# DLRM tower on one core: other tiles' work moved into TensorE's waits for rows, and another opening

### What does this kernel compute?

```python
e = jnp.stack([tbl_0[ids[:, 0]], ..., tbl_25[ids[:, 25]]], axis=1)        # 512 x 26 x 128
all_vecs = jnp.concatenate([dense_proj[:, None, :], e], axis=1)            # 512 x 27 x 128
interactions = jnp.einsum('bnd,bmd->bnm', all_vecs, all_vecs)
rows, cols = np.triu_indices(27, k=1)
z = jnp.concatenate([dense_proj, interactions[:, rows, cols]], axis=1)
h = jnp.concatenate([z, r_dense_proj], axis=1)                             # 512 x 607
h = jnp.maximum(h @ W_top1 + b_top1, 0.0)                                  # 607 -> 512
h = jnp.maximum(h @ W_top2 + b_top2, 0.0)                                  # 512 -> 256
y = h @ W_top3                                                             # 256 -> 1
```

### What was edited?

Five things are changed. In `PROGRAM`, `gram[0]` moves ahead of the second rows step of tile 2, the later rows steps move among the `gram` steps, `three[0]` stands directly behind `two[0]`, and `two[1]` stands ahead of the last rows step of tile 3, with one step of `one[2]` behind it; the clearing of two PSUM banks goes from the start of VectorE's program to the step `last`, 0, and tile 2's store is issued ahead of tile 1's fetch. The ids of the first chunk are compared in PSUM, before they are copied. The first two tables are loaded, rounded and subtracted in parts of 2 and 6 chunks, not 4 and 4. The load of the fifth table waits until the fourth has landed. The warm-up has 4 and 3 matmuls of 512 columns in place of 9 and 8 of 128.

```diff
--- before.py
+++ after.py
@@ -22,7 +22,7 @@
 HALF = CH // 2
 KT = 3
 RAWS = 5
-WARM = (9, 8)
+WARM = (4, 3)
 F32 = mybir.dt.float32
 F32R = mybir.dt.float32r
 I32 = mybir.dt.int32
@@ -43,6 +43,7 @@
 
 
 EARLY = 2
+PARTS = [slice(0, EARLY), slice(EARLY, CH)]
 SPREAD_BANKS = [5, 4]
 
 
@@ -86,10 +87,10 @@
     one = {t: [("one", t, u) for u in range(UC)] for t in range(TILES)}
     two = {t: [("two", t)] for t in range(TILES)}
     three = {t: [("three", t)] for t in range(TILES)}
-    steps += [("last", 0, range(CH))] + rows[2][:1] + [("lastout", 0), ("last", 1, range(HALF))] + rows[2][1:2]
-    steps += gram[0] + [("last", 1, range(HALF, CH))] + rows[2][2:3] + [("lastout", 1), ("add",)]
-    steps += gram[1][:3] + rows[2][3:] + gram[1][3:] + gram[2] + rows[3][:1] + one[0] + rows[3][1:2] + two[0]
-    steps += one[1][:-1] + rows[3][2:3] + one[1][-1:] + three[0] + rows[3][3:] + two[1] + gram[3] + one[2]
+    steps += [("last", 0, range(CH))] + rows[2][:1] + [("lastout", 0), ("last", 1, range(HALF))] + gram[0]
+    steps += [("last", 1, range(HALF, CH))] + rows[2][1:2] + [("lastout", 1), ("add",)] + gram[1][:2] + rows[2][2:3]
+    steps += gram[1][2:] + rows[2][3:] + gram[2] + rows[3][:1] + one[0] + rows[3][1:2] + two[0] + three[0] + one[1]
+    steps += rows[3][2:3] + two[1] + rows[3][3:] + one[2][:1] + gram[3] + one[2][1:]
     steps += three[1] + [("lead", 3)] + two[2] + three[2] + one[3] + two[3] + three[3]
     return steps
 
@@ -102,6 +103,11 @@
 ROW_ENGINE = ["act" if PROGRAM.index(s) < OH_END or n % 2 else "dve" for n, s in enumerate(ROWS)]
 
 
+def hot_done(i, c, s=1):
+
+    return CH * i + c + (s if (i, c) == (0, 0) else 1) + 1
+
+
 def high_done(n, half=1):
 
     return 2 * half + n + 1 if n < 2 else n + 3
@@ -117,7 +123,7 @@
 
 def last_hot_done(h, c):
 
-    return CH * (NP - 1 + h) + c + 1
+    return hot_done(NP - 1 + h, c)
 
 
 def late(t):
@@ -211,7 +217,7 @@
         ids_round = sem("ids_round")
         ids_spread = sem("ids_spread")
         hot_id_set = sem("hot_id_set")
-        first_half_in = [sem(f"first_half_in{s}") for s in range(2)]
+        first_part_in = [sem(f"first_part_in{s}") for s in range(2)]
         hot_id_in = [sem(f"hot_id_in{i}") for i in range(2)]
         raw_in = [sem(f"raw_in{i}") for i in range(RAWS)]
         w1_in = sem("w1_in")
@@ -278,7 +284,7 @@
         def _(sp):
             def load_hot_id(i):
                 if i >= 2:
-                    sp.wait_ge(hot_set, CH * (i - 1))
+                    sp.wait_ge(hot_set, hot_done(i - 2, CH - 1))
                 sp.dma_start(hot_id[:, i % 2], hot_ids[i].partition_broadcast(P)).then_inc(hot_id_in[i % 2], 16)
 
             def load_raw(n):
@@ -288,11 +294,13 @@
 
             sp.dma_start(idx[:], ids).then_inc(ids_in, 16)
             sp.dma_start(ids_i[32:33, :], hot_ids[0:1, BATCH:]).then_inc(first_ids_in[1], 16)
-            sp.dma_start(raw[:, 1, 0:HALF], hot_tables[1][:, 0:HALF]).then_inc(first_half_in[1], 16)
-            sp.dma_start(raw[:, 1, HALF:], hot_tables[1][:, HALF:]).then_inc(raw_in[1], 16)
+            sp.dma_start(raw[:, 1, PARTS[0]], hot_tables[1][:, PARTS[0]]).then_inc(first_part_in[1], 16)
+            sp.dma_start(raw[:, 1, PARTS[1]], hot_tables[1][:, PARTS[1]]).then_inc(raw_in[1], 16)
             load_hot_id(1)
             load_raw(2)
             load_raw(3)
+
+            sp.wait_ge(raw_in[3], 16)
             load_raw(4)
             sp.dma_start(dT[:], dense).then_inc(dense_in, 16)
             sp.dma_start(w1d_sb[:], w1[:, KT:KT + 2, :]).then_inc(w1d_in, 16)
@@ -310,8 +318,8 @@
             save(sp, 0, range(QUAD))
             fetch(sp, 0, BLOCKS)
             save(sp, 1, range(QUAD))
+            save(sp, 2, range(QUAD))
             fetch(sp, 1, BLOCKS)
-            save(sp, 2, range(QUAD))
             fetch(sp, 2, BLOCKS)
             save(sp, 3, range(TWO))
             fetch(sp, 3, BLOCKS[::2])
@@ -421,6 +429,30 @@
                 dve.tensor_tensor(low[:, 1, s, part], raw[:, n % RAWS, part], high[:, 1, s, part].bitcast(F32),
                                   ALU.subtract).then_inc(low_set, 1)
 
+            def low_part(i, h, s):
+                n, part = 2 * i + s, PARTS[h] if i == 0 else slice(HALF * h, HALF * (h + 1))
+                dve.wait_ge(high_set, high_done(n, h))
+                dve.tensor_tensor(low[:, i % 2, s, part], raw[:, n % RAWS, part], high[:, i % 2, s, part].bitcast(F32),
+                                  ALU.subtract).then_inc(low_set, 1)
+
...
             def low_half(i, h):
                 part = slice(HALF * h, HALF * (h + 1))
                 for s in range(2):
@@ -436,17 +468,19 @@
                 for s in range(2):
                     dve.wait_ge(first_ids_in[s], 16)
                     copy(ids_r[32 * s:32 * s + 1, s, :], ids_i[32 * s:32 * s + 1, :]).then_inc(ids_round, 1)
-                for n in GRAM_BANKS[1:]:
-                    dve.memset(bank[n][:], 0.0).then_inc(gram_cleared, 1)
-                dve.wait_ge(ids_spread, 2)
-                copy(hot_id[:, 0, 1, :], bank[SPREAD_BANKS[1]][:].rearrange("p t b -> p (t b)")).then_inc(hot_id_set, 1)
+                dve.wait_ge(ids_spread, 1)
+                dve.tensor_scalar(hot[:, 0, 0, :], bank[SPREAD_BANKS[0]][:].rearrange("p t b -> p (t b)"), row[:, 0:1],
+                                  None, ALU.is_equal).then_inc(hot_set, 1)
+                dve.wait_ge(hot_id_set, 1)
+                dve.tensor_scalar(hot[:, 0, 1, :], hot_id[:, 0, 1, :], row[:, 0:1], None, ALU.is_equal).then_inc(hot_set, 1)
+                low_part(0, 0, 0)
                 dve.wait_ge(hot_id_set, 2)
-                for c in range(EARLY):
-                    first_hot(c)
-                low_half(0, 0)
+                first_hot(1)
+                low_part(0, 0, 1)
                 for c in range(EARLY, HALF):
                     first_hot(c)
-                low_half(0, 1)
+                for s in range(2):
+                    low_part(0, 1, s)
                 for c in range(HALF, CH):
                     first_hot(c)
 
@@ -466,7 +500,11 @@
                 if kind == "hot":
                     hot_half(*at)
                 if kind == "low":
-                    low_half(*at)
+                    for s in range(2):
+                        low_part(*at, s)
+                if kind == "last" and at[0] == 0:
+                    for n in GRAM_BANKS[1:]:
+                        dve.memset(bank[n][:], 0.0).then_inc(gram_cleared, 1)
                 if kind == "lasthot":
                     last_hot(*at)
                 if kind == "lastlow":
@@ -504,13 +542,17 @@
                     copy(high[:, i % 2, s], raw[:, n % RAWS]).then_inc(high_set, 1)
 
             def start():
-                act.wait_ge(ids_spread, 1)
-                copy(hot_id[:, 0, 0, :], bank[SPREAD_BANKS[0]][:].rearrange("p t b -> p (t b)")).then_inc(hot_id_set, 1)
                 for h in range(2):
-                    part = slice(HALF * h, HALF * (h + 1))
                     for s in range(2):
-                        act.wait_ge(first_half_in[s] if h == 0 else raw_in[s], 16)
-                        copy(high[:, 0, s, part], raw[:, s, part]).then_inc(high_set, 1)
+                        if h == 0:
+
+                            act.wait_ge(ids_spread, 2)
+                            if s == 1:
+                                act.wait_ge(hot_set, hot_done(0, 0, 0))
+                            copy(hot_id[:, 0, 1 - s, :], bank[SPREAD_BANKS[1 - s]][:].rearrange("p t b -> p (t b)")
+                                 ).then_inc(hot_id_set, 1)
+                        act.wait_ge(first_part_in[s] if h == 0 else raw_in[s], 16)
+                        copy(high[:, 0, s, PARTS[h]], raw[:, s, PARTS[h]]).then_inc(high_set, 1)
 
             def empty_pair(i):
                 act.wait_ge(hot_used, CH * (i + 1))
@@ -521,8 +563,8 @@
                 return nc.scalar.activation(o, i, ACT.Relu, bias=bias)
 
             act.dma_start(ids_i[0:1, :], hot_ids[0:1, 0:BATCH]).then_inc(first_ids_in[0], 16)
-            act.dma_start(raw[:, 0, 0:HALF], hot_tables[0][:, 0:HALF]).then_inc(first_half_in[0], 16)
-            act.dma_start(raw[:, 0, HALF:], hot_tables[0][:, HALF:]).then_inc(raw_in[0], 16)
+            act.dma_start(raw[:, 0, PARTS[0]], hot_tables[0][:, PARTS[0]]).then_inc(first_part_in[0], 16)
+            act.dma_start(raw[:, 0, PARTS[1]], hot_tables[0][:, PARTS[1]]).then_inc(raw_in[0], 16)
             for step in PROGRAM:
                 kind, at = step[0], step[1:]
                 if kind == "start":
@@ -558,13 +600,13 @@
                 chunks = range(HALF * h, HALF * (h + 1))
                 order = [(c, part, s) for c in chunks for part in (high, low) for s in range(2)]
                 if i == 0 and h == 0:
-                    order = ([(c, part, s) for part in (high, low) for c in range(EARLY) for s in range(2)]
-                             + order[4 * EARLY:])
```

(33 more changed lines are left out.)

### Where does the old version spend its time?

One profiled execution on the slowest core, in us unless ns is written; L12 is line 12 of the kernel. 1 busy time (PEld: TensorE's weight loads), 2 busy tenths in 40 slices (PEclk: granted clock), 3 DMA queues, 4 the chain that ended last, 5 costly groups with the idle time before them and its releaser, 6 DMA issues.

```text
span 100.8 us, 2441 instructions
## 1 busy us (share of the span) xinstructions
PE 94.4 (94%) x1005; PEld 84.5 (84%) x1005; DVE 66.5 (66%) x123; ACT 41.4 (41%) x56; POOL 59.3 (59%) x66
## 2 busy tenths in 40 slices
PE   5999999999999999999988999999996699999991
PEld 5978888888888888888877998999995699998981
DVE  5899999999999999999971328232121424242231
ACT  1690714097399497393952422441411012200200
POOL 5777777777777777777787777777777000000000
PEclk9999999999999999999999999999999999999999
DMA  1999999959949949995121244572562300331000
GB/s 31 217 380 390 385 385 351 360 129 280 377 91 276 402 104 244 394 375 165 44 52 52 57 141 130 121 202 74 131 191 74 86 0 7 106 90 32 7 0 0
DMA packets 8783, 17.46 MB, mean 173 GB/s; under 512 B 4318, under 2 KB 4450, under 8 KB 8772
## 3 DMA queue, kind: packets, MB, share of 16 engines
q1 hardware_dynamic: 6298, 12.70, 38.2%
q0 software_dynamic: 1856, 3.80, 13.6%
q10 hardware_dynamic: 618, 0.80, 2.6%
HBM read 15.74 MB, written 1.55 MB: 172 GB/s over the span
## 4 chain that ended last, share of the span: by engine, by line
POOL 56%; PE 18%; issue 18%; DMA 4%; POOLq 1%; DVE 1%
POOL vecs L339 56%; PE bank_ps L678 5%; PE bank_ps L645 5%; PE bank_ps L624 3%; DMA vecs<-tbl,idx 3%; PE bank_ps L650 2%; DMA idx<-ids 2%; PE bank_ps L691 1%; POOLq L168 1%; DVE h2T L454 1%; PE bank_ps L602 1%; DVE ids_y L459 0%
## 5 line engine op out<-in xcount | busy, mean ns | idle before, releaser
L339 POOL DMA_INDIRECT vecs<-tbl,idx x58 | 58.0, 999 | 18.0 <-issue 17.4
L569 PE MATMUL bank_ps<-hot,high 128*128 128x512 f32 x80 | 26.1, 411 | 0.1
L569 PE MATMUL bank_ps<-hot,low 128*128 128x512 f32 x80 | 25.5, 403 | 0.0
L496 ACT ACTIVATE XT<-bank_ps 128x512 f32<-128x512 f32 (+2 forms) x25 | 19.6, 903 | 10.9 <-PE bank_ps L602 9.3
L403 DVE TENSOR_SCALAR hot<-hot_id,row 128x1024 fp32r<-128x1024 int32 x32 | 22.3, 756 | 0.0
L496 ACT ACTIVATE high<-raw 128x1024 fp32r<-128x1024 f32 (+1 forms) x14 | 13.2, 945 | 16.0 <-DMA raw<-hot_tables 12.6
L569 PEld LDWEIGHTS bank_ps<-hot,low 128*128 128x128 f32 x80 | 15.6, 195 | 3.4
L569 PEld LDWEIGHTS bank_ps<-hot,high 128*128 128x128 f32 x80 | 15.4, 198 | 3.5 <-DVE hot L433 0.3
L624 PEld LDWEIGHTS bank_ps<-XT 128*54 128x54 f32 x512 | 13.2, 130 | 0.6 <-issue 0.5
L624 PE MATMUL bank_ps<-XT 128*54 128x54 f32 x512 | 13.7, 214 | 0.0
L645 PE MATMUL bank_ps<-Z,w_sb 128*128 128x128 f32 x96 | 12.8, 275 | 0.0
(11 more groups left out here) (38 smaller groups left out, 71.5 us busy)
## 6 DMA issues: line engine op xcount, KB each, us to landing
raw<-hot_tables SPq DMA_DIRECT2D x10, 512.0 KB, 7.1
hot_id<-hot_ids SPq DMA_DIRECT2D x5, 512.0 KB, 4.5
scratch<-GT SPq DMA_DIRECT2D x14, 94.5 KB
vecs<-tbl,idx POOLq DMA_INDIRECT x58, 4.0
w_sb<-w SPq DMA_DIRECT2D x1, 768.0 KB, 7.0
Z<-scratch SPq DMA_DIRECT2D x14, 39.0 KB
raw<-hot_tables ACTq DMA_DIRECT2D x2, 256.0 KB, 4.2
raw<-hot_tables SPq DMA_DIRECT2D x2, 256.0 KB, 4.6
```

The source lines that it names most:

```text
L339: pool.indirect_dma_start(vecs[:, t % 2, slot - BASE, :], None, tables[f], bass.IndirectOffsetOnAxis(ap=idx[:, t, f:f + 1], axis=0),).then ...
L496: return nc.scalar.activation(o, i, ACT.Copy)
L569: mm = nc.tensor.matmul(bank[PAIR_BANKS[i % 2][s]][:].rearrange("p t b -> p (t b)"), part[:, i % 2, s, c, :], hot[:, c, s, :], start=c == ...
```

### How long did it take before?

| | |
|---|---|
| time, median of 3 (us) | 103.35 (103.15 to 103.69) |
| time of the profiled execution (us) | 102.78 |
| its span (us) | 100.8 |
| TensorE matmul busy | 94.4 us, 94% |
| VectorE / ScalarE busy | 66.5 / 41.4 us |
| GpSimd busy | 59.3 us, of which 58 gathers 58.0 |
| mean granted TensorE clock | 1.00 |

### What happened to the run time?

New time over old: 1.0415, so slower.

The changed kernel takes 107.62 us (median of 4, 106.99 to 108.89) against 103.25 us: ratio 1.0415, 95% interval 1.0358 to 1.0472. It is 4% slower where 1.3 us less were forecast.

A forecast was written before the change was run, and what follows sets the result against it. Until about 80 us it took TensorE's own matmuls and GpSimd's gathers as the bound; reaching the last rows at 80.5 instead of 79.9, with 1.8 to 1.9 us less behind, made 1.3 us less: 102.0 us, range 101.2 to 103.1.

The forecast's parts named there:

- its gain off the end of the chain: Behind the last gathers' landing: `two[1]` (1.8 us) moves ahead of the last rows, floor from 100.8 to about 99.0 us.
- a side risk: Fifth table's load: holding it back might starve the pair stage by two microseconds; the gain is gone, time 104.0 us.
- The opening gives 0.3 us.: Start of the kernel: denser warm-up and moved clearings, against chunk 2's late low product; matmuls run steadily only 0.3 us earlier.
- much of the gain lost again in front of tile 3's second rows step: Tile 3's second rows step: its gathers land near 71, so much of the start's 0.3 us is lost again.
- nothing in the change speeds them up: GpSimd's last three of 58 gathers: issued up to 77.16, landing at 79.8, not made faster by the change.
- `two[1]` ahead of the last rows takes 1.9 us from the end, and TensorE fills its two waits.: End of the kernel: 1.8 to 1.9 us less behind the last rows; waits of 0.87 and 0.78 fill with work.
- The first and third were foreseen: VectorE's bank clearing (1.03) before `gram[0]`, about even with a 0.7 wait gone; `three[0]` waits 0.8 us for relus.
- Tile 1's Z behind tile 2's store may come late.: Tile 1's Z, fetched behind tile 2's store: if as late as two microseconds, the gain is gone, time 104.0 us.

### Why was the prediction wrong?

The prediction forecast 102.0 us and the changed kernel took 107.62. It read its gain off the end of the chain and took the load held back for a side risk, at two microseconds. That is the step that failed: the hold was the main cause, and in this kernel it cost 3.4 us.

**The main cause: the held load.** The change makes the fifth table's load, and every load behind it on its queue, wait until the fourth has landed. It was named as a risk only, with a price of two microseconds of starvation and 104.0 us. With that one wait taken out of the changed kernel the time is 104.24 us in place of 107.62: 3.4 of the 4.4 us lost. The path runs in three steps. (1) From 11 to 13 us DMA moves 82 GB/s, where the kernel before moved 382. (2) The loads behind, in the order of their queue, land late; the sixth table, issued at 13.80 (before 13.44), is rounded at 22.76 in place of 19.94. (3) ScalarE's copies out of PSUM stand behind that rounding, and TensorE stands 3.0 us in front of the third pair. Moving 512 KB of a load not yet wanted from ahead of the sixth table to behind it, with the wait kept, brought the table 1.06 us earlier and the time to 104.76 us, while the fifth table was rounded 0.3 us later: it is the queue that matters. What could have been read before: ScalarE idled 3.4 us for that very table in the profile of the kernel before, and the three copies behind its rounding, which the third pair needs, ended at 23.73, just when that pair's matmuls began.

**The hold alone costs less.** Put alone into the kernel before, the same wait makes it 104.20 us, a ratio of 1.0087 (1.0049 to 1.0125): 0.9 us. All the rest of the change without the hold costs 0.9 us too, and both together 4.4, so 2.6 us come only where they meet. Three things are seen of this. With the hold alone the sixth table is rounded at 21.72 and not at 22.76; DMA moved 352 GB/s there from 14 to 20 us, and 304 in the changed kernel, which is 0.29 MB less or, by an estimate at 350 GB/s, 0.8 us. Why it moved less isn't shown. The waits for rows of the kernel before take up 1.1 us of the delay (2.3 us of them before, 1.2 with the hold alone), and the new order has none left. And the clock fell in four of nine executions, in the changed kernel in all four.

**A second cost of the same gap: TensorE's clock.** After TensorE had stood 3.0 us in two waits, the granted clock was 0.56 from 26.5 to 30.2 us, the low level of 1.2 GHz for most of it, and the third pair took 9.0 us against 7.4 of a later one: 1.6 us, which the prediction had no term for. It isn't certain to come. With the hold alone in the kernel before, TensorE stood 1.4 us and kept 1.00 in the profile, but four of nine executions had a mean clock of 0.982 to 0.984; of two nearly equal kernels without the hold, both with 2.2 us of waiting, the profile of one kept 1.00 and that of the other fell to 0.50. The Trainium skill, page "TensorE: Matmul & The Clock Gate", part on the HAM clock gate, says that the gate knows two levels, 1.2 and 2.4 GHz, and goes by how busy TensorE has lately been; the profiles agree with the two levels (0.50 for some microseconds behind waits, 1.00 behind steady work), and show that not every such wait is followed by the low one.

**"The opening gives 0.3 us."** For TensorE's own start that was too little, and for the kernel it gave no gain: the kernel before with the new opening alone took 104.97 us (four executions, 103.35 to 105.62, too scattered for an interval). TensorE was 0.6 us early at the end of the first pair. Its matmuls were fast earlier: at 6.12 us three took 1.03 us, where four at 7.87 took 1.91 us before. The denser warm-up is the likely reason; it wasn't tried alone. The prediction saw much of the gain lost again in front of tile 3's second rows step; no wait stands there. But GpSimd's gathers became late. The prediction said that nothing in the change speeds them up, and did not ask what could slow them down. Gathers of the kernel before, and of the changed one without the hold:

```profile
5.03 1.50 DVE L433 TENSOR_SCALAR hot<-hot_id,row 128x1024 fp32r<-128x1024 int32 x2
...
5.67 1.02 POOL L339 DMA_INDIRECT vecs<-tbl,idx  x1 [0.30 <-issue]
...
8.26 1.01 POOL L339 DMA_INDIRECT vecs<-tbl,idx  x1 [0.30 <-issue]
...
26.51 1.02 POOL L339 DMA_INDIRECT vecs<-tbl,idx  x1 [0.30 <-issue]
```

```profile
5.67 1.66 POOL L345 DMA_INDIRECT vecs<-tbl,idx  x1 [0.30 <-issue]
...
6.45 1.41 DVE L463 TENSOR_SCALAR hot<-hot_id,row 128x1024 fp32r<-128x1024 int32 x2
...
8.98 1.43 POOL L345 DMA_INDIRECT vecs<-tbl,idx  x1 [0.30 <-issue]
9.51 2.74 DVE L463 TENSOR_SCALAR hot<-hot_id,row 128x1024 fp32r<-128x1024 int32 x4
...
27.82 1.02 POOL L345 DMA_INDIRECT vecs<-tbl,idx  x1 [0.31 <-issue]
```

The third gather takes 1.66 in place of 1.02 us and the fifth 1.43 in place of 1.01. GpSimd issues one gather behind the other, so the delay stays: the 19th, the last line of either fence, is issued 1.3 us late, and the last at 78.56 in place of 77.16. The 19th also takes 5.3 us from issue to landing in place of 4.3, for a reason that isn't shown. Without the hold TensorE then waits 2.2 us for it, where its landing had been 0.4 us early. This wait leaves the changed kernel without the hold at 104.24 us, a ratio of 1.0087 (1.0054 to 1.0120) to the kernel before. With the hold it doesn't show, as TensorE is later still. So the 3.35 us lost in front of the third pair and the 1.6 in it, less the 2.4 that this wait costs where there is no hold, leave 2.6 us between the two profiled spans (104.8 and 102.2); the medians are 3.4 apart.

**Why the gathers are longer** is read from the traces and not settled. In nine traces 22 gathers start 0.19 to 0.55 us ahead of VectorE's first comparison behind a subtraction, and all 22 are long, 1.1 to 1.5 us; of the 491 others (each kernel's first left out) 32 are over 1.05 us. The opening brings two such meetings before 15 us, where the kernel before had none. The times also move with no change in the opening. Where the first table came late and VectorE with it, the third gather took 0.94 us, and the fourth to sixth 1.21, 1.39 and 2.09; in the kernel before with the new order alone, where it came late too, the third took 1.26 and the fifth 1.20. But with the table in time the third gather, the longest, is 0.78 us ahead and so outside that distance, and the run that was to shift the gathers against VectorE shifted both. The Trainium skill, page "SBUF — State Buffer", section "SBUF: two separate sides", says that VectorE and GpSimd share a pair of ports under an exclusive lock, and that GpSimd can't write the descriptors of its DMAs while some VectorE operations hold it. The long gathers would fit, but gathers inside runs of four comparisons take 1.02 us, so the lock alone doesn't tell which are hit.

**"`two[1]` ahead of the last rows takes 1.9 us from the end, and TensorE fills its two waits."** Right in size: 19.0 us follow the last rows step in place of 20.9. But TensorE came to the step at 85.8, 7 us behind the issue of its last gather, so nothing was bound by the gathers. What counts then is TensorE's own stream: 2.3 us of waits for rows against three new ones of 0.68 (VectorE's clearing of two banks behind its last comparison), 0.80 (`gram[2]` directly behind a rows step and its copy) and 0.79 (`three[0]` behind its relus). The first and third were foreseen, 0.80 was not. The three add up to 2.3 us, as much as the waits that went, and from the last pair on the changed kernel was 0.3 us faster. The new order alone, put into the kernel before, takes 103.34 us, a ratio of 0.9993 (0.9956 to 1.0029): no gain, though its trace shows 1.0 us less from the last pair on. In that trace the first table was 1.8 us late and nothing absorbed it.

**"Tile 1's Z behind tile 2's store may come late."** It didn't: no matmul on Z waits.

What stays open: what makes a gather long, why the hold brings the sixth table 1.0 us later in the changed kernel than alone, what decides whether the clock falls after a wait of some 2 us, and where the order's microsecond goes in the timed runs.

### What carries over to other kernels?

A load held back until another has landed emptied the queue here for 2 us (82 GB/s in place of 382), and every load behind it on that queue can pay; before such a wait is put in, find the load behind it with the least room, not the one that is held. Waits of 3 us on TensorE cost 1.6 us more here, in clock behind them. And waits that a kernel has in front of one engine can also absorb delays from ahead, here 1.1 us of the hold's when it stood alone: to fill them with work can be worth less than their sum.

### What was not expected of the hardware?

- A gather on GpSimd (0.94 to 1.02 us, 128 rows) took 1.1 to 1.7 us in kernels where VectorE's work was timed differently, with no change in the gather: 1.66 for the third, and 1.3 us in all by the 19th.
- Matmuls of 512 columns at 7.87 us took 1.91 us for four, about half rate, while the profile showed a granted clock of 1.00 from the start, and in the changed kernel three at 6.12 us took 1.03. The granted clock in the rows does not show the first microseconds' slow ones.
- The landing of the same first table part differed between executions of kernels with the same opening: rounding began at 5.04 in one, at 6.80 us in another.
